# Latent attention with an expert layer: the query product moved behind the next head's small entry and cut in halves, fourteen folding rounds moved into attention

**Trace summary.** The page is one execution under the profiler, slowest core; times in us unless marked ns, Lnnn a source line. Parts: engine busy times, 40 slices in busy tenths (PEclk is TensorE's granted clock), DMA queues, the critical chain, the costliest instruction groups (busy, mean ns, idle before and its releaser), DMA issues.

```text
span 1471.2 us, 35638 instructions
## 1 busy us (share of the span) xinstructions
PE 1241.6 (84%) x12848; PEld 760.2 (52%) x12848; DVE 1083.6 (74%) x1826; ACT 986.5 (67%) x1901; POOL 778.5 (53%) x408
## 2 busy tenths in 40 slices
PE   6797887888888887999986788888888888799996
PEld 4344554555555554444553455555555555544553
DVE  6548888888888888245577788888888888724555
ACT  6438888888998998011125889988998999701111
POOL 2108999996777774011112777767676767301111
PEclk9759999999999999999998999999999999899999
DMA  8459988888887889500100798888888788850000
GB/s 280 147 174 192 162 185 160 184 174 162 158 163 153 163 155 154 184 1 15 71 22 15 137 157 163 162 157 159 160 156 163 153 163 155 151 177 1 15 14 29
DMA packets 631411, 196.62 MB, mean 134 GB/s; under 512 B 612800, under 2 KB 618048, under 8 KB 630464
## 3 DMA queue, kind: packets, MB, share of 16 engines
q1 hardware_dynamic: 631360, 195.94, 64.0%
HBM read 37.36 MB, written 7.50 MB: 30 GB/s over the span
## 4 chain that ended last, share of the span: by engine, by line
issue 35%; POOL 22%; DVE 16%; ACT 12%; PE 10%; SPq 3%; DMA 1%; DVEq 0%; POOLq 0%; ACTq 0%
DVE nmax L948 7%; ACT ps L714 6%; POOL work L506 5%; POOL work L504 5%; POOL work L508 4%; ACT work L721 4%; POOL work L510 3%; DVE big L988 2%; DVE work L1004 2%; PE ps L1222 2%; PE ps L1218 1%; PE ps L1256 1%; SPq L383 1%; SPq L380 1%; DVE work L968 1%
## 5 line engine op out<-in xcount | busy, mean ns | idle before, releaser
L1004 DVE SCALAR_TENSOR_TENSOR work<-ps,work 128x1024 f16<-128x1024 f32 (+1 forms) x320 | 356.2, 1113 | 100.7 <-ACT work L721 98.4
L714 ACT ACTIVATE ps<-ps,nmax 128x512 f32<-128x512 f32 (+7 forms) x512 | 365.1, 714 | 70.5 <-DVE nmax L948 67.9
L948 DVE TENSOR_REDUCE nmax<-ps 128x1 f32<-128x512 f32 (+7 forms) x512 | 367.0, 748 | 40.7 <-PE ps L1260 40.2
L1256 PE MATMUL ps<-akT,work 128*128 128x512 f16 (+3 forms) x768 | 253.3, 330 | 89.3 <-POOL work L510 56.9
L721 ACT ACTIVATE work<-ps 128x1024 f16<-128x1024 f32 (+1 forms) x320 | 300.4, 939 | 37.5 <-ACT ps L714 3.0
L1300 PE MATMUL ps<-lat,work 128*128 128x64 f16 x2304 | 237.6, 194 | 62.8 <-DVE big L988 50.3
L503 POOL TENSOR_TENSOR work<-work,sin_d 64x1024 f32<-64x1024 f32 x62 | 145.9, 2353 | 261.9 <-DVE work L968 173.5
L1300 PEld LDWEIGHTS ps<-lat,work 128*128 128x128 f16 x2304 | 209.4, 98 | 95.6 <-issue 78.5
L1259 PE MATMUL ps<-akT,work 128*128 128x512 f16 (+3 forms) x768 | 252.0, 328 | 0.0
L1260 PE MATMUL ps<-akT,work 128*128 128x512 f16 (+3 forms) x768 | 251.7, 328 | 0.0
L1302 PE MATMUL ps<-lat,work 128*128 128x64 f16 x2304 | 237.9, 194 | 0.0
(11 more groups left out here) (157 smaller groups left out, 2101.8 us busy)
## 6 DMA issues: line engine op xcount, KB each, us to landing
work<-work SPq DMA_TRANSPOSE x640, 3.2
big<-in_x SPq DMA_DIRECT2D x4, 1024.0 KB, 6.6
big<-in_wot SPq DMA_DIRECT2D x8, 512.0 KB, 4.4
work<-in_wot SPq DMA_DIRECT2D x8, 512.0 KB, 5.1
work<-in_x SPq DMA_DIRECT2D x8, 512.0 KB, 5.2
work<-split_weights SPq DMA_DIRECT2D x2, 2048.0 KB, 14.2
out<-work SPq DMA_DIRECT2D x8, 512.0 KB, 2.8
work<-split_weights SPq DMA_DIRECT2D x2, 1184.0 KB, 8.2
```

The source lines that it names most:

```text
L714: ins = act.activation(scores_of(e)[:, lo:hi], scores_of(e)[:, lo:hi], ACT.Exp, bias=nmax[:, k:k + 1], accum_out=rsum[:, a, i:i + 1])
L948: ins = dve.tensor_reduce(nmax[:, k:k + 1], scores_of(e)[:, lo:hi], AX_X, ALU.max, negate=True)
L1004: dve.scalar_tensor_tensor(out=parts[j][:, cols:2 * cols], in0=scores_of(e)[:, 0:cols], scalar=PSCALE, in1=parts[j][:, 0:cols], op0=ALU.mu ...
L1256: pe.matmul(out, qh[a][:, at], akT_h[:, 2, keys], start=True, stop=False)
```

**Timings so far.**

| | before |
|---|---|
| time, median of 3 | 1479.07 us (1475.93 to 1479.52) |
| the profiled execution's own time | 1473.07 us |
| span in the profile | 1471.2 us |
| TensorE (PE) busy | 1241.6 us, 84% |
| VectorE (DVE) busy | 1083.6 us, 74% |
| ScalarE (ACT) busy | 986.5 us, 67% |
| GpSimd (POOL) busy | 778.5 us, 53% |
| chain that ended last | issue 35%, POOL 22%, DVE 16%, ACT 12%, PE 10%, SPq 3% |

**Reference program.**

```python
# x: (2, 1024, 512) f32; 32 heads, QK_NOPE 128, QK_ROPE 64, V_DIM 128, Q_LORA 192, KV_LORA 64
def attn(x, wq_a, q_norm_w, wq_b, wkv_a, kv_norm_w, wkv_b, wo):
    q = rms_norm(x @ wq_a.T, q_norm_w) @ wq_b.T          # (b, s, 32, 192)
    q_nope, q_pe = q[..., :128], rope(q[..., 128:])
    kv_c, k_pe = split(x @ wkv_a.T, 64);  k_pe = rope(k_pe)
    k_nope, v = split(rms_norm(kv_c, kv_norm_w) @ wkv_b.T, 128)
    scores = (q_nope . k_nope + q_pe . k_pe) / sqrt(192)  # causal
    return (softmax(scores) . v).reshape(b, s, 4096) @ wo.T

def ffn(x):                                               # 16 experts, top 2, rank 64
    delta = einsum("bse,bsr,eor->bso", combine(x), x @ A.T, B)
    return x @ base_w.T + base_b + delta * 0.5

x = x + layernorm(attn(layernorm(x)))
x = x + layernorm(ffn(layernorm(x)))
```

**Change tried.** Three things are done together. The query entry moves to the second place of a head: in entry 1 of a head the query of the other head is made (head 1 of the same pair, or head 0 of the next), so that one query product instead of two stands ahead of attention. Each query is handled in two halves of 512 columns, with a semaphore for each half and each step; the high and the low part of a half lie side by side in the same bytes of `qv`. Only two folds stay ahead of attention, and they are issued after the projections; the fourteen others are done one per pair of heads in the first sequence, the query half of a round in entry 1 and the value half in entry 3, through PSUM bank 6, which is also the accumulator of head 0. One staging area in the place of the last two pairs of `big` takes their weights, loaded by DMA in four parts during the second head of the pair before. On VectorE the normalisation moves ahead of the row maximum of a later entry.

```diff
-FOLDS = NH // FOLD
-STAGES = 4
+EARLY = 2
+LATE = NH // FOLD - EARLY
...
-ENTRIES = [x for a in range(2) for x in [("S", a, tiles) for tiles in TILES] + [("Q", a, ())]]
+ENTRIES = [x for a in range(2) for x in [("S", a, TILES[0]), ("Q", 1 - a, ())] + [("S", a, tiles) for tiles in TILES[1:]]]
...
-HEAD_START, HEAD_END = (0, NE // 2), (NE // 2 - 2, NE - 2)
-Q_SLOT = (NE // 2 - 1, NE - 1)
+HEAD_START, HEAD_END = (0, NE // 2), (NE // 2 - 1, NE - 1)
+Q_SLOT = (1, NE // 2 + 1)
 SLOTS = 3
 LAG = 5
-INVERT_AT, NORM_AT = (9, 2), (10, 3)
-SUMS_AT = {"pe": (6, 9), "act": (6, 8), "dve": (7, 9)}
-FIRST_BANK = (0, 6)
-SUMS_BANK = 7
-
-
-def fold_bank(u):
-
-    return 2 if u > 1 and u % 2 == 0 else 4
-
-
-def project_bank(j):
-
-    return 4 + (j + 2) % GROUP
+INVERT_AT, NORM_AT = (10, 4), (11, 5)
+SUMS_AT = {"pe": (6, 8), "act": (6, 8), "dve": (7, 9)}
+FOLD_AT = {"pe": (1, 3), "act": (1, 3), "dve": (2, 4)}
+FIRST_BANK = 0
+SUMS_BANK, FOLD_BANK = 7, 6
+EARLY_BANK = 4
...
+    early = [fold_staging(*carve(half, SEQ, SEQ)) for half in carve(work, *[2 * SEQ] * EARLY)]
...
+    late = fold_staging(*(of_pairs(half, PAIRS - 2, SEQ) for half in range(2)))
...
+    def head_of_query(b, p, e):
+
+        return head_no(b, p, 1) if e == Q_SLOT[0] else head_no(b, p + 1, 0)
...
-        for u in range(2):
-            load_fold(u)
+        for u in range(EARLY):
+            load_fold(u, early[u], early_loaded)
         sp.dma_start(wqp[:, :, :, :], io["wqp"][:, :, :, :]).then_inc(wqp_loaded, 16)
-        for u in range(2, FOLDS):
-            load_fold(u)
-        sp.wait_ge(a_ak_lo, NT)
-        sp.wait_ge(wov_folded, FOLDS)
         for dst, src in ((wb_raw, io["wb"]), (war_raw, io["war"])):
             sp.dma_start(tiles(dst, KC), by_chunk(src)).then_inc(ffn_w_loaded, 16)
+        sp.wait_ge(a_ak_lo, NT)
+        load_fold(EARLY, late, late_loaded)
...
-        def pair(b, p, first):
-            for e, (kind, _, _) in enumerate(ENTRIES):
+        def pair(b, p, first, fold):
+            n = 0
+            for e, (kind, a, _) in enumerate(ENTRIES):
                 if kind == "S":
+                    if fold and a == 1:
+                        if n == 0:
+                            sp.wait_ge(late_lo, p * 2 + 2)
+                        if n < 4:
+                            load_part(p + (EARLY + 1), n)
+                        n += 1
                     turn_parts(b, p, first, e)
+
+        def load_part(u, n):
+
+            dst, src = tuple(zip(late, (io["wqn"], io["wk"], io["wv"], io["wot"])))[n]
+            sp.dma_start(dst[:, :, :], src[:, ds(u * FOLD, FOLD), :]).then_inc(late_loaded, 16)
...
-            pool.wait_ge(q_ready, n)
-            pool.wait_ge(q_swapped, n + 1)
-            pool.wait_ge(q_swapped_dve, n - b)
-            pool.tensor_tensor(qv[a][rows, :], qv[a][rows, :], sin_d[rows, :], ALU.mult)
-            pool.tensor_tensor(qf[rows, :], qf[rows, :], cos_d[rows, :], ALU.mult).then_inc(q_step, 1)
-            pool.wait_ge(q_step, n * 3 + (1 - 3 * (b + 1)))
-            pool.tensor_tensor(qf[rows, :], qf[rows, :], qv[a][rows, :], ALU.add).then_inc(q_step, 1)
-            pool.wait_ge(q_step, n * 3 + (2 - 3 * (b + 1)))
-            pool.tensor_tensor(qh[a][:, :], qf[:, :], one.broadcast_to([P, SEQ]), ALU.mult).then_inc(q_step, 1)
-            pool.wait_ge(q_step, n * 3 + (3 - 3 * (b + 1)))
-            pool.tensor_tensor(ql[a][:, :], qf[:, :], qh[a][:, :], ALU.subtract).then_inc(q_ready, 1)
+            for c in range(2):
+                cols, step = half(c), 3 * c - 6 * (b + 1)
+                pool.wait_ge(q_ready[1 - c], n + c)
+                pool.wait_ge(q_swapped[c], n + 1)
+                pool.wait_ge(q_swapped_dve[c], n - b)
+                pool.tensor_tensor(qv[a][rows, cols], qv[a][rows, cols], sin_d[rows, cols], ALU.mult)
+                pool.tensor_tensor(qf[rows, cols], qf[rows, cols], cos_d[rows, cols], ALU.mult).then_inc(q_step, 1)
+                pool.wait_ge(q_step, n * 6 + (step + 1))
+                pool.tensor_tensor(qf[rows, cols], qf[rows, cols], qv[a][rows, cols], ALU.add).then_inc(q_step, 1)
+                pool.wait_ge(q_step, n * 6 + (step + 2))
+                pool.tensor_tensor(query_part(a, 0, cols), qf[:, cols], one.broadcast_to([P, BANK]), ALU.mult).then_inc(q_step, 1)
+                pool.wait_ge(q_step, n * 6 + (step + 3))
+                pool.tensor_tensor(query_part(a, 1, cols), qf[:, cols], query_part(a, 0, cols), ALU.subtract).then_inc(q_ready[c], 1)
...
         def query(n, bank):
 
-            act.wait_ge(query_filled, n + 1)
-            act.wait_ge(q_ready, n)
-            act.activation(qf.rearrange("p (h s) -> p h s", h=2), ps[:, bank:bank + 2, :], ACT.Copy,
-                           scale=1.0 / WSCALE).then_inc(q_copied, 1)
+            for c in range(2):
+                act.wait_ge(query_filled[c], n + 1)
+                act.wait_ge(q_ready[c], n)
+                act.activation(qf[:, half(c)], ps[:, bank + c, :], ACT.Copy, scale=1.0 / WSCALE).then_inc(q_copied[c], 1)
 
         def exchange(n, a):
 
-            act.wait_ge(q_copied, n + 1)
-            act.activation(qv[a][LOW_HALF, :], qf[HIGH_HALF, :], ACT.Copy).then_inc(q_swapped, 1)
+            for c in range(2):
+                act.wait_ge(q_copied[c], n + 1)
+                act.activation(qv[a][LOW_HALF, half(c)], qf[HIGH_HALF, half(c)], ACT.Copy).then_inc(q_swapped[c], 1)
...
-        def pair(b, p, first, last):
+        def pair(b, p, first, last, fold):
             for e in range(NE):
                 entry(b, p, first, e, last)
-                if first and e == 0:
-                    query(b * NH + 1, FIRST_BANK[1])
-                    exchange(b * NH + 1, 1)
+                if fold and e == FOLD_AT["act"][0]:
+                    act.wait_ge(late_folded, p * 2 + 1)
+                    fold_queries(p + EARLY, FOLD_BANK).then_inc(late_hi, 1)
+                if fold and e == FOLD_AT["act"][1]:
+                    act.wait_ge(late_folded, p * 2 + 2)
+                    fold_values(p + EARLY, FOLD_BANK).then_inc(late_hi, 1)
...
         def exchange(n, a):
 
-            dve.wait_ge(q_copied, n + 1)
-            dve.tensor_copy(qv[a][HIGH_HALF, :], qf[LOW_HALF, :]).then_inc(q_swapped_dve, 1)
+            for c in range(2):
+                dve.wait_ge(q_copied[c], n + 1)
+                dve.tensor_copy(qv[a][HIGH_HALF, half(c)], qf[LOW_HALF, half(c)]).then_inc(q_swapped_dve[c], 1)
...
-        def pair(b, p, first, last):
+        def pair(b, p, first, last, fold):
             for e in range(NE):
+                if e == NORM_AT[1] and not first:
+                    normalise(b, p - 1, 1)
+                if e == NORM_AT[0]:
+                    normalise(b, p, 0)
                 largest(b, p, e)
-                if e == 0 and not first:
-                    exchange(head_no(b, p, 1), 1)
-                if e == 1 and first:
-                    exchange(head_no(b, p, 1), 1)
-                if e - 1 == Q_SLOT[0] and not last:
-                    exchange(head_no(b, p + 1, 0), 0)
                 if e:
                     low_part(b, p, e - 1)
+                elif not first:
+                    low_part(b, p - 1, NE - 1)
+                if e in Q_SLOT and not (last and e == Q_SLOT[1]):
+                    exchange(head_of_query(b, p, e), ENTRIES[e][1])
                 if e == INVERT_AT[1] and not first:
                     invert(b, p - 1, 1)
-                if e == NORM_AT[1] and not first:
-                    normalise(b, p - 1, 1)
                 if e == INVERT_AT[0]:
                     invert(b, p, 0)
-                if e == NORM_AT[0]:
-                    normalise(b, p, 0)
                 if e in SUMS_AT["dve"] and not first:
                     turn_sums(b, p - 1, SUMS_AT["dve"].index(e))
+                if fold and e == FOLD_AT["dve"][0]:
+                    dve.wait_ge(late_hi, p * 2 + 1)
+                    fold_queries(p + EARLY, FOLD_BANK).then_inc(late_lo, 1)
+                if fold and e == FOLD_AT["dve"][1]:
+                    dve.wait_ge(late_hi, p * 2 + 2)
+                    fold_values(p + EARLY, FOLD_BANK).then_inc(late_lo, 1)
...
-                fold(1)
+                pe.wait_ge(early_loaded, EARLY * 64)
+                pe.wait_ge(a_rms, NGROUP)
+                for u in range(EARLY):
+                    fold_queries(early[u], EARLY_BANK + u).then_inc(q_folded, 1)
+                    fold_values(early[u], EARLY_BANK + EARLY + u).then_inc(wov_folded, 1)
             turn_latents(t + 1)
 
-        def fold(u):
-            wqn, wk, wv, wot = staging[u % STAGES]
-            bank = fold_bank(u)
-            if u < 2:
-                pe.wait_ge(a_rms, u + 1)
-            else:
-                pe.wait_ge(fold_lo, max(u - 1, 2))
-            pe.wait_ge(fold_loaded[u % STAGES], (u // STAGES + 1) * 64)
+        def fold_queries(staging, bank):
+            wqn, wk = staging[0:2]
             for t in range(2):
```

(181 more changed lines are left out.)

111 lines of the change are left out of this document (54 added, 57 removed).

**Forecast.** Folds ahead of attention were taken as TensorE-only work in the chain, attention as engines chained through three score slots. 1479 - 42 (folds moved out) + 28 (folds inside) - 13 (query) = 1452 us, range 1425 to 1484.

**After the run.** The edit cost 1.5% of the run time.

The kernel after took 1499.51 us (median of 4 runs, 1494.73 to 1502.42), the kernel before in the same comparison 1477.5 us (1473.9 to 1479.52); the ratio is 1.0149, 95% interval 1.0114 to 1.0183. The forecast was 1452 us, in a range of 1425 to 1484.

A forecast was written before the change was run, and what follows sets the result against it.

The forecast's parts named there:

- Folding ahead of attention: Before the first attention: taking twelve TensorE-only folds, 3.7 us each, off the chain and delaying two saves 42 us.
- Folding inside attention: In fourteen pairs of the first sequence: folds mostly show, costing 1.5 to 2.5 us a pair, 28 us in all.
- The way to the other side that was named: In folding pairs: folds stall TensorE in order, 5 us a pair (70 us), no query gain, 1507 us; slower 0.18.
- The query: In 64 heads: at most 42 us of TensorE's wait for GpSimd, against 26 us more ScalarE work; gain 13 us net.
- the half for tile 7: In each head: this half of the query will still come late; no separate size given.

**Why the prediction was wrong.**

The prediction was a sum of three terms: 42 us saved by taking twelve folding rounds off the path ahead of attention, 28 us lost by folding inside it, 13 us gained net by the earlier query in halves. It forecast 1452 us; 1499.5 us were measured.

- **Folding ahead of attention: right.** The forecast was 42 us for taking the rounds of weight folding out of the chain ahead of attention. The first row maximum came at 57.6 us in place of 105.5 us, 47.9 us earlier. The stretch that left the path had been TensorE alone, at 3.7 us a round and a granted clock of 0.59, which is mostly the lower of its levels of 1.2 and 2.4 GHz. The size hangs on that clock: in the kernel before with only its query work cut in halves, whose folding instructions are the same, the clock from 40 to 115 us was 0.90 instead of 0.66, and the first row maximum came at 89.4 us. Against that execution the saving would be 32 us, an estimate from the two starts.
- **Folding inside attention: right.** Forecast were 1.5 to 2.5 us a pair, as most of a round's work was expected to show in full pipelines. Pairs with a round in them last 33.64 us and pairs without 31.52 us, so 2.12 us a round, 30 us for fourteen. Of the 2.12 us TensorE is busy for 1.68, and its idle time grows by 0.44 only. It does wait in a round, 0.83 us for the DMA of the weights and 1.36 us for VectorE to empty the bank that the next weighing uses, but its other waits shrink nearly as much. The way to the other side that was named, folds that stall TensorE for 5 us a pair, did not come about.
- **The query: the step that failed, and the main cause of the outcome.** It was booked as a gain of 13 us. In the attention of the second sequence, where nothing is folded and the rest of the change acts alone, a pair of heads rose from 29.84 to 31.52 us, at a granted clock of 1.00 in both kernels, and the stage by 24.8 us. This is measured. The first attention rose by 51.2 us, of which the rounds are 30; the other 21 us are put down to the same cause by subtraction. Together that is about 46 us, and the sum is -48 + 30 + 46 = +28 us, beside 29.4 us measured between the two spans.

What was wrong in that step? Its quantities were right: TensorE had waited 6.6 us in 147 for GpSimd's rotation, and that wait is gone, and the half for tile 7, which was expected to come late still, did not hold TensorE either; two ScalarE copies of 0.604 us stand for one of 1.019 us, two exchanges of 0.618 for one of 1.053, together 0.37 us a head where 0.4 was booked. The error was to count the vanished wait as time saved. TensorE's waiting for VectorE's last step on a head's sums fell too, from 9.3 to 2.7 us in 147, but its waiting for the low part that frees a score slot rose from 7.2 to 23.0 us, more than was removed in both places, and ScalarE's for row maxima rose from 7.1 to 15.2 us. The three engines of the scores run as a ring over three slots; a wait in it shows where the ring's time appears, and its end is no gain by itself. The sum also had no term for VectorE's new order, in which the normalisation of a head stands ahead of a row maximum.

How the 1.68 us a pair divides is shown in part.

- **The halves.** With the query work alone cut in halves in the kernel before, place and semaphores left as they were, a pair took 30.47 us where the granted clock stayed at 1.00, 0.63 us more. The kernel was slower by 2.8% (2.0 to 3.6%), but the granted clock was lower there too, and pairs in which it fell lasted 32.0 us. There the longer work goes through GpSimd: the rotation and split of one head takes 12.03 us in ten instructions and 11.08 us in five, and TensorE's wait for it grew from 6.6 to 10.6 us in 147. It is not shown that the halves cost as much in the new arrangement, where GpSimd holds only 3% of the chain.
- **VectorE's order.** With the normalisation put back behind the row maximum and the low part in the kernel after, a pair took 30.75 us where the clock stayed at 1.00, 0.77 us less than 31.52. In about every second pair the clock fell, these lasted 32.2 to 32.5 us, and the mean of 31.58 us hides the gain. Nor does the gain show with a folding round in the pair: pairs with a round at the full clock took 33.3 to 33.6 us, beside 33.64 in the kernel after. The whole kernel took 1510.3 us, 1.0295 times the kernel before.
- **The rest.** If the two added up, 0.3 us a pair would be left for the new place of the query. That they add up is not shown, and the cause of the rest stays open. Two simple readings of it are refuted: with the wide entry ahead of the query in place of the narrow one a pair took 31.99 us, and with VectorE's exchange behind the next row maximum 32.04 us. A kernel with the query in its new place and whole, which would have divided the loss cleanly, was not run.

The Trainium skill, "Perfetto Trace Analysis", section "Optimizing Scalar/DVE Operations", says that breaking up instructions may let work end sooner where ScalarE and VectorE aren't saturated but cause bubbles on others, and that larger operations can improve throughput where the engine is saturated. Here ScalarE was busy 65.62 of 74 us before, and the halves alone made a pair 0.63 us longer, which agrees with the second half of that advice; how much of it came through ScalarE and how much through GpSimd no run separates.

**What to carry to other kernels.**

When engines form a ring over a few buffers, the removal of one engine's wait is worth nothing until it is shown that another does not take it over; count only the change in the longest loop, and take added work on nearly full engines at its full price. The same holds for a wait that appears: the two new waits of a folding round add up to 2.2 us, and TensorE's idle time grew by 0.44. Price a split of an instruction on every engine that it passes through, the slow one too: five more instructions a head cost GpSimd 0.95 us. Moving serial set-up work (3.7 us a round at the lower clock) inside a full pipeline (2.12 us a round) paid only 18 us of 48. A second sequence that doesn't contain the moved work is a free control that separates it from what else was changed.

**What the runs showed that was not expected.**

TensorE's own wait for GpSimd reacts steeply to a small delay: one row maximum of 1.23 us placed ahead of VectorE's exchange turned no wait into 20.0 us of 147, though a pair grew by only 0.5 us. And a mean over equal pairs can hide a gain: with the normalisation put back, pairs of 30.8 and of 32.2 to 32.5 us took turns by twos, and their mean was 31.6 us, beside 31.5 in the kernel after. The long ones are just those in which the clock fell for a part of the pair, so that its mean was 0.95; TensorE was busy 1.4 to 1.7 us longer in them for the same products, the other engines no longer than in the short ones. So the granted clock of single periods belongs beside their lengths before two variants are called equal.
